# Placing selects, word copies and packs in a panel loop (graph attention and graph convolution, one core)

## The chip, the cores and the metric

One Trainium2 chip, one of its cores. The metric is the time of one execution on the device in microseconds (us). Engines are named as in the profile: PE (TensorE), DVE (VectorE), ACT (ScalarE), POOL (GpSimd), SP (the queue that issues loads).

## The reference

Two graph layers over 4096 nodes with 128 features, each with a residual and a layer norm. `adj` is a 4096 x 4096 matrix of zeros and ones with about two ones in a row.

```python
...
# layer 0: attention over neighbours, 4 heads of 32
mask = (A + eye) > 0
Wh = (H @ W.T).reshape(n, HEADS, D_K)
e = score_l[:, :, None] + score_r.T[None, :, :]
e = where(e >= 0, e, 0.2 * e)
alpha = softmax(where(mask, e, -inf), axis=2)
out = elu(einsum('nhm,mhd->nhd', alpha, Wh))
...
# layer 1: normalised sum over neighbours
A2 = A + 2 * eye
dis = rsqrt(A2.sum(1))
out = relu((A2 * dis[:, None] * dis[None, :]) @ X @ W.T + b)
...
x = layernorm(x + layer0(x, adj))
x = layernorm(x + layer1(x, adj))
```

## The kernel before

`sparse_path` does the work (a general path behind it runs only for matrices that are too dense). The rows are cut into 8 panels of 512, a panel into 4 tiles of 128.

**A panel, q.** SP loads its adjacency, 8 MB, in 8 pieces of 1 MB into the 8 slots of `ring`; a slot is loaded again when PE has packed it (line 336), and at most three loads are under way (line 339). PE packs each slot with 16 small matmuls into words of 16 bits in PSUM (`pack`, line 379, matmuls on 392). ACT copies the packed words to SBUF (`words`, 609). DVE's `find` (790) takes the greatest 16 words of each row with MAX8 (799), turns them into up to 16 column keys, and counts the degree; on the way PE sums degrees to the row's first place in the panel's edge list (`firsts`, 397) and ACT measures distances to it (`distances`, 623). `place` (870) makes 0/1 matrices of the distances, PE spreads the rows' data to edges with them (`hand_out`, 412), ACT copies the result to `edge_data` (678), and `index` (880) forms each edge's row and column. The edges stand in 9 chunks of 128. POOL gathers the table row of each edge's column with 9 indirect DMAs (353).

**The attention of a panel** follows one turn later: `scores` (919) takes each segment's greatest score with two scans over the edges turned into rows (938, 942); PE turns edges to rows and back (`turn_starts`, `turn_best`, `turn_back`, 441 to 455), ACT copies the turned segment starts (`starts_t`, 690, a single buffer). `weigh` (947) waits for the exponentials that ACT makes (684) and multiplies the gathered rows (964, 971). `choose` (320) makes one select matrix for each chunk: one comparison of 128 or 256 columns, on line 323. POOL makes those of chunks 0 to 3 behind its gathers (357, `SHARE` = 4), DVE makes 4 to 8 as the last thing of its turn (`selects`, 915). PE's `add_up` (466) sums the weighted rows with the selects.

**The norm of a panel** follows another turn later: `attend` (977) divides, ACT takes the exponential of the ELU (`elu_exp`, 638), PE brings x into rows (`turn_x`, 457), `moment` (1007) forms mean and variance, ACT the roots (`root_var`, 643). Then ACT writes the scaled rows and stores them (`scale_out`, 650) and writes `hidden` (`hide`, 663).

**The order of the work** is written out by hand for each engine, and each engine works its list in order. A turn q of the loop handles panel q's words and edges, panel q-1's attention and panel q-2's norm. `alternate` (124) takes one step from each of its parts in turn; a step ends at a `yield`, and `settle` waits for the steps marked so far, so that a dependent instruction sees its operand. DVE's turn (1039) is `find`, `place`, `attend` of q-2, `index`, then `moment` of q-2 alternating with `scores` and `weigh` of q-1, then the five `selects`. ACT's turn (669) is `words`, `distances`, the copy of `edge_data`, `elu_exp`, `root_var`, the exponential of the scores, `scale_out`, the copy of `starts_t`, `hide`, the sign count (`count_words`, 617) and `root_degree` (632). PE's turn (517) is the pack of slot 0 of the next panel, `firsts`, slot 1, `hand_out`, `turn_x`, slots 2 and 3, `turn_starts`, `turn_best`, `turn_back`, slots 4 to 7, `add_up` of q-1.

After eight turns two more drain the older panels. Then the second layer begins: POOL gathers 72 chunks of scaled rows (366) and PE sums them, panel by panel.

Of the kernel before, what the change touches and what calls it, by code (L numbers as in the profile page):

```python
# [14 lines left out]
P = 128  # L15
# [28 lines left out]
SHARE = 4  # L44
# [100 lines left out]

def sparse_path(nc, flag, table_rows, scaled_rows, consts, line, x_rows, x_cols, adj_cols, w0, w0_t, a_l, a_r, w1_t,
# [4 lines left out]
    with ExitStack() as ctx:  # L151
# [76 lines left out]
        starts_t = sb("starts_t", [SEGS, LONG])  # L228
# [65 lines left out]
        share_ready, select_ready = sem("share_ready"), sem("select_ready")  # L294
# [49 lines left out]
        def _(pool):  # L344
            pool.wait_ge(table_stored, 16 * PIECES)
            for q in range(PANELS):
# [10 lines left out]
                for c in range(SHARE):  # L357
                    choose(nc.gpsimd, select[:, half, c, :], c, edge_data[:, half, c, ROW:ROW + 1], share_ready)
# [13 lines left out]
        def _(pe):  # L372
# [84 lines left out]
            def turn_x(q):  # L457

                wait(pe, moments_ready, TILES * q)
                for j in range(TILES):  # L460
                    t = TILES * q + j
                    ins = nc.tensor.matmul(ps_x[:, j * D:(j + 1) * D], lhsT=x_t[:, t * P:(t + 1) * P],
                                           rhs=cst[:, C_IDENT:C_IDENT + P], start=True, stop=True)
                ins.then_inc(x_turned, 1)

            def add_up(q):

                half = q % 2
                pe.wait_ge(select_ready, (CHUNKS - SHARE) * (q + 1))
                wait(pe, share_ready, SHARE * (q + 1))  # L470
# [46 lines left out]
            for q in range(PANELS + 2):  # L517
# [7 lines left out]
                if q < PANELS:  # L525
                    for k in (2, 3):
                        pack(q + 1, k)
                    turn_starts(q)
                if q == PANELS:
# [5 lines left out]
                if 1 <= q <= PANELS:  # L535
                    turn_best(q - 1)
                    turn_back(q - 1)
                if q < PANELS:
                    for k in (4, 5, 6, 7):
# [39 lines left out]
        def _(act):  # L579
# [88 lines left out]

            for q in range(PANELS + 2):
                if q < PANELS:  # L670
                    words(q)
# [860 lines left out]
```

## Time and profile before

| | us |
|---|---|
| median of 3 runs | 382.38 (382.31 to 387.32) |
| the profiled execution | 383.17 |
| its span in the trace | 381.1 |
| DVE busy | 223.1 |
| PE busy | 216.3 |
| POOL busy | 168.7 |
| ACT busy | 121.6 |

The span is what the trace covers; 2.1 us of the execution lie around it. The rows below carry times in us from the span's start. A group's mean is in nanoseconds. "[2.98 <-ACT ...]" behind a row says how long the engine stood idle before it and whose work ended that.

### The profile page before, as it was taken

To read this page: it belongs to the slowest core of one execution; us is meant where nothing else is said; L and a number is where in the kernel's file an instruction comes from. 1 tells how busy PE (TensorE), PEld (TensorE's weight loads), DVE (VectorE), ACT (ScalarE), POOL (GpSimd) and SP (SyncE) were. 2 spreads that over 40 slices of the span, in tenths; PEclk is the share of its full clock that TensorE was granted. 3 is DMA by queue.
4 is the path that set the end of the run, shared out by engine and by line. 5 is a ranking of instruction groups with operands and counts; after the bars stand their busy time and mean duration, and the time that the engine had idled before them with its cause. 6 is when DMAs were issued, how large, how long until landed. Compare 5 with 4: busy or idle time off the path is not lost.

```text
span 381.1 us, 6521 instructions
## 1 busy us (share of the span) xinstructions
PE 216.3 (57%) x2275; PEld 179.9 (47%) x2280; DVE 223.1 (59%) x1062; ACT 121.6 (32%) x301; POOL 168.7 (44%) x180
## 2 busy tenths in 40 slices
PE   6672232485745736826917624672547785967830
PEld 2661231475645735816817624641335564645620
DVE  0211836789869789599698688456505262563330
ACT  3231221233333513612622523342404143324211
POOL 0000057074660751733814805700577777777700
PEclk9995555556585585565655655798579698799885
DMA  6999999999999999997951201200122323322211
GB/s 217 432 407 423 422 423 391 417 406 399 415 412 426 421 408 372 382 385 301 401 218 24 73 1 32 63 28 1 41 55 52 80 78 83 84 76 60 77 37 33
DMA packets 21769, 86.27 MB, mean 226 GB/s; under 512 B 4066, under 2 KB 8675, under 8 KB 13539
## 3 DMA queue, kind: packets, MB, share of 16 engines
q1 hardware_dynamic: 9938, 69.44, 44.7%
q0 software_dynamic: 4608, 9.74, 10.0%
q10 hardware_dynamic: 7186, 6.62, 5.1%
q8 instruction: 20, 0.33, 0.3%
q14 instruction: 17, 0.14, 0.1%
HBM read 79.36 MB, written 6.42 MB: 225 GB/s over the span
## 4 chain that ended last, share of the span: by engine, by line
DVE 37%; POOL 18%; DMA 16%; issue 10%; ACT 9%; PE 6%; SPq 1%; ACTq 0%; POOLq 0%; DVEq 0%
POOL s_ring L366 18%; DMA s_ring<-adj_cols 14%; DVE s_top L799 3%; PE s_ps_att L476 3%; ACT s_scaled L656 3%; DVE s_power L805 2%; DVE s_spread L876 2%; ACT s_hidden L666 2%; DVE s_att L1003 2%; ACT s_sign L620 1%; DVE s_rest_keys L843 1%; DVE s_top L817 1%; DVE s_att L995 1%; DVE s_stats L1022 1%; DVE s_att_exp L1013 1%
## 5 line engine op out<-in xcount | busy, mean ns | idle before, releaser
L353 POOL DMA_INDIRECT s_gathered<-table_rows,s_all_idx x72 | 70.7, 983 | 147.4 <-DVE s_all_idx L906 115.6
L366 POOL DMA_INDIRECT s_ring<-scaled_rows,s_all_idx x72 | 70.6, 980 | 45.7 <-DMA scaled_rows<-s_scaled 24.1
L476 PE MATMUL s_ps_att<-s_gathered,s_select 128*128 128x136 f32 x240 | 46.4, 378 | 4.0 <-DVE s_gathered L971 4.0
L476 PEld LDWEIGHTS s_ps_att<-s_gathered,s_select 128*128 128x128 f32 x240 | 45.1, 282 | 4.8 <-issue 4.8
L572 PE MATMUL s_ps_att<-s_ring 128*128 128x256 f32 (+1 forms) x144 | 31.9, 373 | 20.1 <-DMA s_ring<-scaled_rows,s_all_idx 20.1
L392 PE MATMUL s_ps_words<-s_pack_w,s_ring 128*128 128x8 bf16 x1024 | 33.0, 168 | 16.4 <-DMA s_ring<-adj_cols 16.3
L1083 DVE SCALAR_TENSOR_TENSOR s_att<-s_ps_seg,s_dis,s_bias_sb 128x128 f32<-128x128 f32 x32 | 9.0, 344 | 55.1 <-PE s_ps_seg L551 55.1
L392 PEld LDWEIGHTS s_ps_words<-s_pack_w,s_ring 128*128 128x128 bf16 x1024 | 30.7, 103 | 22.3 <-DMA s_ring<-adj_cols 19.0
L629 ACT ACTIVATE s_distance<-s_cst,s_off_middle 128x512 f16<-128x512 f32 (+1 forms) x32 | 19.6, 683 | 61.7 <-DVE s_off_middle L847 61.7
L572 PEld LDWEIGHTS s_ps_att<-s_ring 128*128 128x128 f32 x144 | 25.3, 203 | 29.0 <-DMA s_ring<-scaled_rows,s_all_idx 26.2
L799 DVE MAX8 s_top<-s_words_sb 128x8 f32<-128x128 f32 x64 | 13.1, 278 | 34.7 <-ACT s_words_sb L614 34.7
L420 PE MATMUL s_ps_edge<-s_row_data,s_spread 128*128 128x26 bf16 x120 | 10.6, 183 | 34.2 <-DVE s_spread L876 34.2
L323 POOL TENSOR_SCALAR s_select<-s_cst,s_edge_data 128x256 f32<-128x256 f32 (+1 forms) x32 | 27.2, 864 | 0.3
L420 PEld LDWEIGHTS s_ps_edge<-s_row_data,s_spread 128*128 128x128 bf16 x120 | 9.8, 104 | 34.8 <-DVE s_spread L876 34.8
L484 PE MATMUL s_ps_words<-s_row_data,s_ones_w 128*128 128x512 bf16 x77 | 21.3, 426 | 0.9 <-issue 0.8
L323 DVE TENSOR_SCALAR s_ring<-s_cst,s_all_row 128x256 f32<-128x256 f32 (+1 forms) x72 | 19.0, 342 | 0.0
L562 PE MATMUL s_ps_att<-s_two_ident,s_scaled 128*128 128x128 f32 x64 | 12.0, 350 | 11.6 <-ACT s_scaled L707 11.6
L401 PE MATMUL s_ps_first<-s_degree_w,s_before_w 128*128 128x4 bf16 x8 | 1.5, 184 | 29.9 <-DVE s_degree_w L832 29.9
L728 ACT ACTIVATE s_agg_cols<-s_ps_att 128x512 f32<-128x512 f32 x8 | 4.8, 597 | 38.1 <-PE s_ps_att L572 38.1
L562 PEld LDWEIGHTS s_ps_att<-s_two_ident,s_scaled 128*128 128x128 f32 x64 | 11.2, 262 | 11.8 <-ACT s_scaled L707 11.8
L401 PEld LDWEIGHTS s_ps_first<-s_degree_w,s_before_w 128*128 128x128 bf16 x8 | 0.8, 103 | 30.6 <-DVE s_degree_w L832 30.6
L614 ACT ACTIVATE s_words_sb<-s_ps_words 128x512 f32<-128x512 f32 x16 | 8.6, 588 | 19.6 <-PE s_ps_words L392 19.6
(169 smaller groups left out, 494.2 us busy)
## 6 DMA issues: line engine op xcount, KB each, us to landing
s_ring<-adj_cols SPq DMA_DIRECT2D x64, 1024.0 KB, 8.6
table_rows<-s_table ACTq DMA_DIRECT2D x4, 544.0 KB, 16.4
s_x_t<-x_cols SPq DMA_DIRECT2D x4, 512.0 KB, 8.3
scaled_rows<-s_scaled ACTq DMA_DIRECT2D x8, 256.0 KB, 5.7
out<-s_result ACTq DMA_DIRECT2D x8, 256.0 KB, 2.5
s_gathered<-table_rows,s_all_idx POOLq DMA_INDIRECT x72
s_ring<-scaled_rows,s_all_idx POOLq DMA_INDIRECT x72, 2.6
s_cst<-consts SPq DMA_DIRECT2D x1, 212.5 KB, 2.8
```

Source lines behind the costliest of these rows:

```text
L323: eng.tensor_scalar(out_cols[:, 0:hi - lo], cst[:, C_ROWS + lo:C_ROWS + hi], row, None, ALU.is_equal)\
L353: pool.indirect_dma_start(out=gathered[:, half, c, :], out_offset=None, in_=table_rows, in_offset=bass.IndirectOffsetOnAxis(ap=all_idx[:, ...
L366: pool.indirect_dma_start(out=rows2[:, q, c, :], out_offset=None, in_=scaled_rows, in_offset=bass.IndirectOffsetOnAxis(ap=all_idx[:, q, c: ...
L392: ins = nc.tensor.matmul(ps_words[:, j, w:w + BWORDS], lhsT=values[:, b, j * P:(j + 1) * P, 1], rhs=pack_w[:], start=False, stop=True, ski ...
L420: nc.tensor.matmul(edge_out[:, c, :], lhsT=rows, rhs=row_data[:, t, 0:TAKEN], start=(j == TILES_OF[c][0]), stop=True, skip_group_check=True)
L476: ins = nc.tensor.matmul(att_out[:, j // 2, j % 2, :], lhsT=select_cols(half, c, j), rhs=gathered[:, half, c, :], start=(c == WINDOW[j][0] ...
L484: nc.tensor.matmul(ps_words[:, 0:2, :].rearrange("p j w -> p (j w)"), lhsT=ones_w[:], rhs=row_data[:].rearrange("p t s -> p (t s)")[:, 0:B ...
L562: nc.tensor.matmul(out_cols[:, j * P:(j + 1) * P], lhsT=scaled[:, half, j, :], rhs=two_ident[:], start=(j == 0), stop=True, skip_group_che ...
L572: ins = nc.tensor.matmul(out_cols[:, cols], lhsT=rows2[:, q, c, :], rhs=select2[:, q % SELECTS, c, 0:len(TILES_OF[c]) * P], start=False, s ...
L629: nc.scalar.activation(distance[:, j, 0:(hi - lo) * P], cst[:, C_EDGES + lo * P:C_EDGES + hi * P], ACT.Abs, bias=off_middle[:, j:j + 1]).t ...
L656: nc.scalar.activation(scaled[:, half, j, :], att[:, half, j, :], ACT.Identity, scale=rstd_dis[:, j:j + 1], bias=off_mean_dis[:, j:j + 1])\
L799: nc.vector.max(top[:, 0, j, 8 * s:8 * s + 8], words_sb[:, j, s * WORDS // 2:(s + 1) * WORDS // 2]).then_inc(words_read, 1)
```

## The change

All nine selects of a panel go to DVE: four of them are taken one by one into the steps of the alternation that ends a turn, beginning at its sixth round, and the other five into the next turn's `find` (behind the last panel: into `attend`). ACT copies the next panel's words behind the exponential of the scores, ahead of `scale_out` and `hide`; the copy of segment starts, the sign count and the degree roots come ahead of that exponential. The segment starts get two buffers. PE packs slot 4 behind `turn_starts` and slot 5 behind `turn_best`. `turn_x` uses the transpose operation. The checks of the input (`judge`) are a function now, at their old place in the order.

```diff
-SHARE = 4
+def some(part, steps):
+    for _ in range(steps):
+        yield next(part, None)
...
-        starts_t = sb("starts_t", [SEGS, LONG])
+        starts_t = sb("starts_t", [SEGS, 2, LONG])
...
# POOL
-                for c in range(SHARE):
-                    choose(nc.gpsimd, select[:, half, c, :], c, edge_data[:, half, c, ROW:ROW + 1], share_ready)
...
# PE
-                    ins = nc.tensor.matmul(ps_x[:, j * D:(j + 1) * D], lhsT=x_t[:, t * P:(t + 1) * P],
-                                           rhs=cst[:, C_IDENT:C_IDENT + P], start=True, stop=True)
+                    ins = nc.tensor.transpose(ps_x[:, j * D:(j + 1) * D], x_t[:, t * P:(t + 1) * P],
+                                              cst[:, C_IDENT:C_IDENT + P])
...
-                pe.wait_ge(select_ready, (CHUNKS - SHARE) * (q + 1))
-                wait(pe, share_ready, SHARE * (q + 1))
+                pe.wait_ge(select_ready, CHUNKS * (q + 1))
...
                     turn_starts(q)
+                    pack(q + 1, 4)
...
                     turn_best(q - 1)
+                if q < PANELS:
+                    pack(q + 1, 5)
+                if 1 <= q <= PANELS:
                     turn_back(q - 1)
                 if q < PANELS:
-                    for k in (4, 5, 6, 7):
+                    for k in (6, 7):
                         pack(q + 1, k)
...
# ACT
+            words(0)
             for q in range(PANELS + 2):
                 if q < PANELS:
-                    words(q)
                     distances(q)
...
-                    wait(act, share_ready, SHARE * (q - 1))
...
                     root_var(q - 2)
+                if q < PANELS:
+                    act.wait_ge(starts_turned, q + 1)
+                    wait(act, scanned, q - 1)
+                    nc.scalar.activation(starts_t[:, q % 2, :], starts_out, ACT.Copy).then_inc(starts_saved, 1)
+                    count_words(q)
+                    root_degree(q)
                 if 1 <= q <= PANELS:
                     act.wait_ge(score_ready, q)
                     nc.scalar.activation(prob[:], score[:], ACT.Exp).then_inc(score_exp, 1)
+                if q + 1 < PANELS:
+                    words(q + 1)
                 if q >= 2:
                     scale_out(q - 2)
-                if q < PANELS:
-                    act.wait_ge(starts_turned, q + 1)
-                    wait(act, scanned, q)
-                    nc.scalar.activation(starts_t[:], starts_out, ACT.Copy).then_inc(starts_saved, 1)
-                if q >= 2:
                     hide(q - 2)
-                if q < PANELS:
-                    count_words(q)
-                    root_degree(q)
...
# DVE
             def selects(q):
-                for c in range(SHARE, CHUNKS):
+                for c in range(CHUNKS):
                     choose(nc.vector, select[:, q % 2, c, :], c, edge_data[:, q % 2, c, ROW:ROW + 1], select_ready)
+                    yield
...
+            chosen = iter(())
             for q in range(PANELS + 2):
+                normed = moment(q - 2) if q >= 2 else iter(())
+                scored = in_turn(scores(q - 1), weigh(q - 1)) if 1 <= q <= PANELS else iter(())
                 if q < PANELS:
-                    alternate(find(q))
+                    alternate(find(q), chosen)
                     place(q)
-                if q >= 2:
-                    alternate(attend(q - 2))
-                if q < PANELS:
+                    if q >= 2:
+                        alternate(attend(q - 2))
                     alternate(index(q))
...
-                alternate(*([moment(q - 2)] if q >= 2 else []),
-                          *([in_turn(scores(q - 1), weigh(q - 1))] if 1 <= q <= PANELS else []))
-                if q < PANELS:
-                    selects(q)
+                    chosen = selects(q)
+                    alternate(normed, scored, later(5, some(chosen, 4)))
+                else:
+                    alternate(attend(q - 2), chosen)
+                    if q == PANELS:
+                        judge()
+                    alternate(normed, scored)
```

## Rows read from the trace of the kernel before

**Rows 1.** The page: the span, and the chain that ended last by engine.
```profile
span 381.1 us, 6521 instructions
...
DVE 37%; POOL 18%; DMA 16%; issue 10%; ACT 9%; PE 6%; SPq 1%; ACTq 0%; POOLq 0%; DVEq 0%
```

**Rows 2.** The chain in order of time: start, us, what; word copies of panels 3 and 7.
```profile
107.25 0.59 ACT s_words_sb L614
...
213.99 0.59 ACT s_words_sb L614
```

**Rows 3.** Timeline of DVE, panel 4's turn: start, us, instruction, [idle before].
```profile
161.36 1.65 DVE L799 MAX8 s_top<-s_words_sb 128x8 f32<-128x128 f32 x8 [2.98 <-ACT s_words_sb L614]
163.04 0.84 DVE L805 TENSOR_SCALAR s_power<-s_top 128x64 int32<-128x64 int32 x1
...
166.04 0.23 DVE L817 TENSOR_TENSOR s_top<-s_top,s_power 128x64 f32<-128x64 f32 x1
166.30 0.20 DVE L805 TENSOR_SCALAR s_power<-s_top 128x64 int32<-128x64 int32 x1
166.41 0.18 DVE L807 TENSOR_SCALAR s_exponent<-s_top 128x64 int32<-128x64 int32 x1
...
171.47 1.11 DVE L876 TENSOR_SCALAR s_spread<-s_distance,s_degree 128x384 bf16<-128x384 f16 x4
...
176.77 0.69 DVE L1013 SCALAR_TENSOR_TENSOR s_att_exp<-s_att_exp,s_ps_x 128x512 f32<-128x512 f32 x1
...
182.06 0.23 DVE L964 TENSOR_TENSOR s_gathered<-s_prob,s_counts 128x72 f32<-128x72 f32 x1 [0.33 <-ACT s_prob L684]
...
183.74 1.32 DVE L323 TENSOR_SCALAR s_select<-s_cst,s_edge_data 128x256 f32<-128x256 f32 x5
```

**Rows 4.** Timeline of ACT, the end of the same turn.
```profile
180.33 0.21 ACT L648 ACTIVATE s_rstd<-s_log_var 128x4 f32<-128x4 f32 x1
181.76 0.26 ACT L684 ACTIVATE s_prob<-s_score 128x72 f32<-128x72 f32 x1 [1.22 <-DVE s_score L959]
...
184.02 0.30 ACT L690 ACTIVATE s_starts_t<-s_ps_first 36x160 f32<-36x160 f32 x1 [0.46 <-ACT s_scaled L656]
...
185.76 1.14 ACT L620 ACTIVATE s_sign<-s_words_sb,s_eps 128x1024 bf16<-128x1024 f32 x1
...
187.32 1.07 ACT L614 ACTIVATE s_words_sb<-s_ps_words 128x512 f32<-128x512 f32 x2
```

**Rows 5.** Timeline of PE: last packs of panels 2, 3 and 5.
```profile
80.35 0.59 PE L392 MATMUL s_ps_words<-s_pack_w,s_ring 128*128 128x8 bf16 x16 [0.67 <-DMA s_ring<-adj_cols]
...
102.74 0.59 PE L392 MATMUL s_ps_words<-s_pack_w,s_ring 128*128 128x8 bf16 x16 [0.46 <-DMA s_ring<-adj_cols]
...
180.93 1.87 PE L392 MATMUL s_ps_words<-s_pack_w,s_ring 128*128 128x8 bf16 x64
```

**Rows 6.** Timeline of POOL: the selects of one panel and a gather of the next.
```profile
162.04 3.35 POOL L323 TENSOR_SCALAR s_select<-s_cst,s_edge_data 128x128 f32<-128x128 f32 x4
...
184.00 0.95 POOL L353 DMA_INDIRECT s_gathered<-table_rows,s_all_idx  x1 [0.30 <-issue]
```

**Rows 7.** Timeline of DVE, panel 0: the first row of `find` and the one behind it.
```profile
36.82 1.65 DVE L799 MAX8 s_top<-s_words_sb 128x8 f32<-128x128 f32 x8 [10.91 <-ACT s_words_sb L614]
...
45.49 1.11 DVE L876 TENSOR_SCALAR s_spread<-s_distance,s_degree 128x384 bf16<-128x384 f16 x4
```

**Rows 8.** Two stretches: length, busy us (instructions) of each engine, PEclk, DMA share, GB/s.
```profile
107.00:134.00 27.00, 15.76 (x235) 14.49 (x234) 21.74 (x105) 10.40 (x27) 12.60 (x14) 0.62 1.02 421
134.00:160.60 26.60, 15.45 (x232) 14.18 (x231) 21.84 (x105) 9.95 (x24) 11.81 (x14) 0.62 1.00 388
```

**Rows 9.** The tile of the selects: DVE's instructions, least, median and greatest ns.
```profile
L323 DVE TENSOR_SCALAR s_select<-s_cst,s_edge_data x40: 281/347/474, 50.3 to 238.4; 128x256 f32<-128x256 f32 x24, 128x128 f32<-128x128 f32 x16
```

**Rows 10.** Timelines of PE and DVE in the turn after the last panel.
```profile
236.74 6.72 PE L476 MATMUL s_ps_att<-s_gathered,s_select 128*128 128x136 f32 x30 [2.03 <-DVE s_gathered L971]
...
243.50 0.17 DVE L989 TENSOR_TENSOR s_quotient<-s_ps_att,s_alone 128x16 f32<-128x16 f32 x1 [4.72 <-PE s_ps_att L476]
```

More of the change, by code:

```diff
@@ L143, in in_turn, with some_now @@
         yield from part
+def some(part, steps):
+    for _ in range(steps):
+        yield next(part, None)
+def some_now(part, steps):
+    for _ in range(steps):
+        next(part, None)
 def sparse_path(nc, flag, table_rows, scaled_rows, consts, line, x_rows, x_cols, adj_cols, w0, w0_t, a_l, a_r, w1_t,
@@ L293, in sparse_path @@
         vec_score, vec_weight = sem("vec_score"), sem("vec_weight")
-        share_ready, select_ready = sem("share_ready"), sem("select_ready")
+        select_ready = sem("select_ready")
         best_ready, best_turned, scanned, seg_back = (sem("best_ready"), sem("best_turned"), sem("scanned"),
@@ L937, in scores @@
                 dve.wait_ge(best_turned, q + 1)
-                mark(nc.vector.tensor_tensor_scan(so_far[:, 0:LONG - 1], starts_t[:, 0:LONG - 1],
+                mark(nc.vector.tensor_tensor_scan(so_far[:, 0:LONG - 1], starts_t[:, half, 0:LONG - 1],
                                                   seg_out[:, 0:LONG - 1], -FAR, ALU.add, ALU.max))
@@ L941, in scores @@
                 settle()
-                nc.vector.tensor_tensor_scan(greatest[:, LONG - 2:HALO - 1:-1], starts_t[:, LONG - 1:HALO:-1],
+                nc.vector.tensor_tensor_scan(greatest[:, LONG - 2:HALO - 1:-1], starts_t[:, half, LONG - 1:HALO:-1],
                                              so_far[:, LONG - 2:HALO - 1:-1], -FAR, ALU.add, ALU.max)\
@@ L1037, in moment, with judge @@
                     .then_inc(mean_ready, 1)
+            def judge():
+                mark, settle = running(dve, vec_flag)
+                cut = [bad[:, k * BLOCKS:(k + 1) * BLOCKS] for k in range(3)]
+                over, missed = (bad[:, 3 * BLOCKS + k * PANELS:3 * BLOCKS + (k + 1) * PANELS] for k in range(2))
+                dve.wait_ge(words_signed, PANELS)
+                mark(nc.vector.tensor_scalar(cut[0], degree[:], float(SLOTS), None, ALU.is_gt),
+                     nc.vector.tensor_tensor(cut[1], first[:], cst[:, C_LOW:C_HIGH], ALU.is_lt),
+                     nc.vector.tensor_tensor(cut[2], behind[:], cst[:, C_HIGH:C_ROWS], ALU.is_gt),
+                     nc.vector.tensor_scalar(over, left_over[:], UNIT, None, ALU.is_ge),
+                     nc.vector.tensor_scalar(found[:], found[:], 2.0, -float(TILES * WORDS), ALU.mult, ALU.add))
+                settle()
+                mark(nc.vector.tensor_tensor(missed, found[:], signs[:], ALU.not_equal))
+                settle()
+                nc.vector.tensor_reduce(bad_row[:], bad[:], AX_X, ALU.add).then_inc(bad_ready, 1)
@@ L1046, in _ @@
                     alternate(index(q))
-                if q == PANELS:
-                    mark, settle = running(dve, vec_flag)
-                    cut = [bad[:, k * BLOCKS:(k + 1) * BLOCKS] for k in range(3)]
-                    over, missed = (bad[:, 3 * BLOCKS + k * PANELS:3 * BLOCKS + (k + 1) * PANELS] for k in range(2))
-                    dve.wait_ge(words_signed, PANELS)
-                    mark(nc.vector.tensor_scalar(cut[0], degree[:], float(SLOTS), None, ALU.is_gt),
-                         nc.vector.tensor_tensor(cut[1], first[:], cst[:, C_LOW:C_HIGH], ALU.is_lt),
-                         nc.vector.tensor_tensor(cut[2], behind[:], cst[:, C_HIGH:C_ROWS], ALU.is_gt),
-                         nc.vector.tensor_scalar(over, left_over[:], UNIT, None, ALU.is_ge),
-                         nc.vector.tensor_scalar(found[:], found[:], 2.0, -float(TILES * WORDS), ALU.mult, ALU.add))
-                    settle()
-                    mark(nc.vector.tensor_tensor(missed, found[:], signs[:], ALU.not_equal))
-                    settle()
-                    nc.vector.tensor_reduce(bad_row[:], bad[:], AX_X, ALU.add).then_inc(bad_ready, 1)
```

## Prediction

> **What bounds the kernel now.** I read the page first: the span is 381.1 us, and the chain of work that ended last lies 37% on DVE and 18% on POOL [rows 1]. The POOL part is the second layer's row gathers, which begin after the eight panels and which the change doesn't touch. So the question is how long the panels take. The chain in order of time answers it: the copy of the packed words (line 614) starts at 107.25 for panel 3 and at 213.99 for panel 7 [rows 2], four panels in 106.74 us, 26.69 us each. This is the loop that the change works on.
>
> What fills the 26.69 us is seen in DVE's timeline of panel 4's turn [rows 3]. `find` runs from 161.36 to 171.47, then `place`, `attend` and `index` up to 176.77, then `moment` alternating with `scores` and `weigh`; the exponentiated scores are used at 182.06, and five selects start at 183.74 and end at 185.06. Then DVE has nothing to do for 2.98 us: it waits for the words of the next panel. ACT's timeline tells why [rows 4]: the copy at 187.32 stands behind the scaling, `hide`, the sign count (185.76) and the degree roots, though PE had begun the last four packs at 180.93 and needed 1.87 us for them [rows 5], to 182.8. The words lay ready for 4.5 us.
>
> Two more bounds matter. First, POOL: its four selects of a panel ran from 162.04 for 3.35 us [rows 6], inside `find`. There L805 took 0.84 us, and 0.20 us when it came again at 166.30 [rows 3]. Panel 0, whose `find` had no POOL select beside it, needed 8.67 us (36.82 to 45.49) [rows 7], against 10.11. Second, the loads. The last load of panel 2 let its pack go at 80.35 and that of panel 3 at 102.74 [rows 5], 22.39 us apart; from 107 to 134 us the DMA engines were busy throughout, at 421 GB/s [rows 8]. A panel moves 8 x 1.049 MB of adjacency, 0.63 MB of gathered rows and 0.26 MB of scaled rows, 9.28 MB, or 22.0 us at 421 GB/s. So no loop can be shorter than about 22.0 to 22.4 us while loads last; up to panel 3 they already set the pace.
>
> **The change, part by part.**
>
> *Words ahead of scaling.* On ACT the copy now stands behind the exponential of the scores and ahead of `scale_out` and `hide`. The wait of 2.98 us at `find` goes, if nothing else holds it: the last pack would end near 181.9 (two packs instead of four behind `turn_back`, so 0.93 us less of the 1.87 [rows 5]) and ACT is free after the exponential. What is late next is DVE itself. `scale_out` and `hide` come about a microsecond later (one copy of words, 1.07 us [rows 4]); nobody waits for them but the store of scaled rows, which only decides after the last panel, where no words are left. If ACT is held by words whose loads are late, that is the loads' bound and no new one.
>
> *Sign count, degree roots and starts ahead of the exponential.* This is the price. ACT ends the variance root with the instruction at 180.33, and the next one can start some 0.1 us behind it, at 180.44 (the rows of ACT overlap by as much). The copy of starts takes 0.30 us; from the sign count to the words copy of before are 187.32 - 185.76 = 1.56 us, the roots included [rows 4]. So the exponential starts near 182.30 instead of 181.76, 0.54 us late, and DVE's product at 182.06 with it. The bounds are 0 (ACT started these earlier) and 1.86 us (nothing of them beside DVE's work); the rows give the middle. The second buffer of starts lets the copy go before the scan of the older panel; in the row of 184.02 it was ACT that came late, not the buffer, so of itself it is worth nothing.
>
> *All selects on DVE.* POOL's four go, and with them the stretched `find`: 10.11 - 8.67 = 1.44 us a panel gained. DVE gets one select of 128 columns and three of 256. A select of DVE took 281 ns at the least and 347 ns in the median [rows 9]; I take 0.28 for 128 columns and 0.35 for 256. Two neighbours on DVE overlap by 0.1 us when they don't depend on each other (L805 and L807 start 0.11 apart, L805 lasting 0.20) and not at all when the second waits for the first (L817 at 166.04 lasts 0.23, L805 starts at 166.30) [rows 3]. So a select put between two dependent steps adds its time less some 0.22 us: 0.13 for 256 columns, 0.06 for 128. Elsewhere it adds its time less 0.1: 0.25 and 0.18. From below this is 0 each (all in gaps), from above the full 0.35.
>
> Following the new order: of the four early selects the first two come before the exponential's result, within the 0.54 us that I have already charged; the third stands ahead of a dependent step (0.13), the fourth between two independent products (0.25). Of the five in the next `find`, the first stands between two maxima (0.25), two more of 256 and two of 128 columns ahead of dependent steps (2 x 0.13 + 2 x 0.06). That is 0.38 and 0.63 us. The five selects at the end of the panel go.
>
> *Packs between the transposes, transposes by the transpose operation.* Eight packs stay eight. Pack 4 stands ahead of `turn_best` and pack 5 ahead of `turn_back`, in gaps where PE waited for DVE. Both wait for their load, and behind them in PE's queue the scans' inputs wait. Loads 4 and 5 land three and two loads ahead of the last, 8.4 and 5.6 us at 22.4 / 8 = 2.8 us each; at the shortest loop the last lands some 1.4 us before the next `find`, so load 5 lands 7.0 us before it, and `turn_back`, which ran just ahead of the packs of 180.93, lies about 4 us ahead of the end of DVE's work at 185.06. I cost it at nothing; from the rows it could cost the loads' interval of 2.8 us if they came one later. The transposes of x are shorter or longer by at most their few microseconds; the product that reads them at 176.77 has waited for DVE, and I cost them at nothing.
>
> **The sum.** DVE's loop becomes: `find` 8.67 + 0.63; `place` to `index` 5.30 (171.47 to 176.77); to the product with the exponential 5.29 (to 182.06) + 0.54; from there to the end of the weighting 1.68 (to 183.74) + 0.38. That is 22.49 us. The loads want 22.0 to 22.4. With two loops so near each other neither runs without waiting for the other now and then; I take 22.8 us, 0.3 over DVE's sum, a choice and no row.
>
> Panel 2's words stay bound by the load that let the pack go at 80.35; its pack and copy lead to a `find` at 81.7 (0.6 us to the copy, 0.73 from a copy to `find`, as 187.32 stands to 161.36 + 26.69). Five loops on, panel 7's `find` starts at 81.7 + 5 x 22.8 = 195.7. Before it was 213.99 + 0.73 = 214.7. The gain there is 19.0 us.
>
> Behind it two panels drain. `add_up` of panel 6 started at 236.74 and took 6.7 us, and DVE waited 4.72 us for it [rows 10]. In panel 7's turn `find` is 0.8 us shorter and the products 0.7 us later, so `add_up` comes as before. But five selects that stood in this idle stretch now alternate with `attend`: 3 x 0.13 + 2 x 0.18 = 0.75 us, of which I count 0.6, as POOL's selects no longer run beside. The gathers behind keep their length. So the profiled execution, 383.17 us (381.1 and 2.1 around it), falls by 18.4 to 364.8. The median of the runs lies 0.8 lower than this execution; the forecast is 364.0.
>
> **Rivals.**
>
> *The loads set the loop.* Between 134 and 160.6 us the engines were as busy, but moved 388 GB/s [rows 8]; 9.28 MB then take 23.9 us, panel 7 starts at 201.2, and the time is 382.4 - 13.5 + 0.6 = 369.5. For it: the share was 1.02 there. Against it: part of that fall is loads that waited for free slots of the ring, and 421 GB/s stood just before. The Trainium skill, page SBUF — State Buffer, section "A bandwidth-pool intuition that's wrong (but worth ruling out)", gives about 358 GB/s between HBM and a core; by that a panel would take an estimated 25.9 us and the time would be near 379.5. This case's 421 GB/s disagrees with it, and I give it 0.01, inside the loads' 0.12.
>
> *Nothing is hidden between dependent steps.* All nine selects cost 0.35 us: 3.15 instead of 1.01, and the loop is 24.6 us. Panel 7 starts at 204.7, the drain loses another microsecond, the time is 374.0. For it: five selects in a row took 1.32 us, about 0.26 each, so they are no small change to DVE. Against it: the overlaps above.
>
> *The words come no earlier.* If some wait keeps the copy where it was, only POOL's 0.8 us net a panel are gained, some 4 us: 378. The packs ended 4.5 us before the copy, which speaks against it.
>
> *Selects and gathers get into each other's way: slower.* All nine selects now stand in the stretch in which POOL writes its nine gathers (0.95 us each, from `index` on). If a gather holds a DVE select as POOL's select held L805, 0.84 instead of 0.20, each pays 0.64: 5.8 us, a loop of 28.3 us, panel 7's start at 223, and a time of 391. It decides from 0.43 us a select, where the 3.9 us gained are gone. The Trainium skill has the rule for it (SBUF — State Buffer, section "SBUF: two separate sides"): DVE and GpSimd share a pair of ports that one instruction holds whole, the other blocks. Against it stands a row: the five selects from 183.74 ran beside the gather of 184.00, which took 0.95 us [rows 3, 6], and took 1.32 us together.
>
> **How the numbers follow.** The forecast's case has 0.73; loads as the loop 0.12; nothing hidden 0.08; words no earlier 0.04; selects against gathers 0.03. The forecast's own range is 361 to 367.5: a loop of 22.1 us (loads alone) gives 360.5, and one of 23.4 367. To the other cases it goes on to 372. Two per cent, about what a measurement of this kernel can tell from no change, is 7.6 us, that is 374.7. Faster: the forecast, the loads and half of the unhidden case, 0.89; within: the other half and the late words, 0.08; slower 0.03.
>
> **What would show it.** Right: DVE's wait for words gone or under a microsecond from panel 4 on; L805 at 0.2 us each time; word copies 22.5 to 23 us apart from panel 3 on; a wait of DVE for the exponential of about half a microsecond; POOL with gathers only; the same 90 us of gathers behind. Wrong: packs on PE that wait for loads in every panel, with DMA busy throughout to 190 us, would mean that the loads are the loop; selects of 0.5 us and more beside gathers would mean the ports; a `turn_back` behind a waiting pack 5 would mean that the order on PE costs what I put at nothing.

## The result and the profile after

The changed kernel took 366.65 us in the median of 4 runs (364.08 to 370.15), the kernel before 384.23 us beside it (382.31 to 387.32): a ratio of 0.951, interval 0.941 to 0.962. A repeat gave 366.34 us in 6 runs (365.38 to 367.27), ratio 0.956, interval 0.952 to 0.960. Forecast were 364.0 us and a range of 360.5 to 372.0, so the prediction holds, 2.6 us above its middle; the kernel before, too, was 1.9 us slower beside it than the 382.38 us from which the forecast was made. The profile shown here is the repeat's, an execution of 365.89 us, near the median.

| stretch of the span, us | before | after | difference | forecast |
|---|---|---|---|---|
| to panel 7's `find` | 214.72 | 195.47 | -19.25 | -19.0 |
| from there to the last store of scaled rows | 52.72 | 53.79 | +1.07 | +0.6 |
| from there to the end of the span | 113.66 | 114.54 | +0.88 | 0 |
| span | 381.1 | 363.8 | -17.3 | -18.4 |

The page of the changed kernel, its span and the chain that ended last by engine:

```profile
span 363.8 us, 6447 instructions
...
DMA 54%; POOL 19%; DVE 9%; issue 7%; PE 5%; ACT 3%; SPq 1%; POOLq 0%; DVEq 0%; ACTq 0%
```

Against [rows 1] DVE's 37% have become 9%, and DMA's 16% are 54%: the chain now follows loads of adjacency. DVE has not become idle; the chain takes the releaser that came last. The windows of two panels of the loop (length, busy us of each engine, PEclk, DMA share, GB/s), as in [rows 8]:

```profile
125.30:148.50 23.20, 15.02 (x229) 13.63 (x228) 21.52 (x112) 10.08 (x24) 9.25 (x10) 0.65 1.01 403
148.50:171.80 23.30, 15.23 (x229) 13.87 (x229) 21.30 (x111) 10.08 (x24) 10.02 (x10) 0.57 1.01 402
```

DVE is busy for 21.3 to 21.5 us of 23.2 and 23.3, and the DMA engines all the time. The next fence is DVE's timeline, the `find` of panels 2 to 4 and then panel 6's turn, as [rows 3]:

```profile
81.35 0.88 DVE L811 MAX8 s_top<-s_words_sb 128x8 f32<-128x128 f32 x4 [1.46 <-ACT s_words_sb L626]
...
103.85 0.86 DVE L811 MAX8 s_top<-s_words_sb 128x8 f32<-128x128 f32 x4
...
126.38 0.86 DVE L811 MAX8 s_top<-s_words_sb 128x8 f32<-128x128 f32 x4
...
172.57 0.87 DVE L811 MAX8 s_top<-s_words_sb 128x8 f32<-128x128 f32 x4 [0.69 <-ACT s_words_sb L626]
...
174.64 0.21 DVE L817 TENSOR_SCALAR s_power<-s_top 128x64 int32<-128x64 int32 x1
...
181.93 1.11 DVE L888 TENSOR_SCALAR s_spread<-s_distance,s_degree 128x384 bf16<-128x384 f16 x4
...
187.23 0.69 DVE L1026 SCALAR_TENSOR_TENSOR s_att_exp<-s_att_exp,s_ps_x 128x512 f32<-128x512 f32 x1
...
192.05 0.23 DVE L972 TENSOR_TENSOR s_score<-s_score,s_shift 128x72 f32<-128x72 f32 x1
192.19 0.41 DVE L334 TENSOR_SCALAR s_select<-s_cst,s_edge_data 128x256 f32<-128x256 f32 x1
192.91 0.23 DVE L977 TENSOR_TENSOR s_gathered<-s_prob,s_counts 128x72 f32<-128x72 f32 x1 [0.31 <-ACT s_prob L702]
...
195.47 0.87 DVE L811 MAX8 s_top<-s_words_sb 128x8 f32<-128x128 f32 x4 [0.37 <-ACT s_words_sb L626]
```

The first two turns of these take 22.50 and 22.53 us and end in no wait; later ones wait for words, 0.69 and 0.37 us here where it was 2.98, and the five from 81.35 to 195.47 take 22.82 us each in the mean. L817, the L805 of before, takes 0.21 us, not 0.84. A select (L334) stands alone between two steps. The exponential is waited for again (0.31). ACT and PE tell what the words themselves wait for, first ACT's timeline at the word copies of panels 2, 3 and 7, then PE's at the last packs of panels 3 to 7:

```profile
80.61 1.09 ACT L626 ACTIVATE s_words_sb<-s_ps_words 128x512 f32<-128x512 f32 x2 [2.92 <-PE s_ps_words L401]
...
102.65 1.09 ACT L626 ACTIVATE s_words_sb<-s_ps_words 128x512 f32<-128x512 f32 x2 [0.94 <-PE s_ps_words L401]
...
194.73 1.09 ACT L626 ACTIVATE s_words_sb<-s_ps_words 128x512 f32<-128x512 f32 x2 [1.85 <-PE s_ps_words L401]
```

```profile
102.02 0.59 PE L401 MATMUL s_ps_words<-s_pack_w,s_ring 128*128 128x8 bf16 x16 [1.19 <-DMA s_ring<-adj_cols]
...
124.71 0.59 PE L401 MATMUL s_ps_words<-s_pack_w,s_ring 128*128 128x8 bf16 x16 [1.36 <-DMA s_ring<-adj_cols]
...
147.91 0.59 PE L401 MATMUL s_ps_words<-s_pack_w,s_ring 128*128 128x8 bf16 x16 [2.02 <-DMA s_ring<-adj_cols]
...
171.20 0.59 PE L401 MATMUL s_ps_words<-s_pack_w,s_ring 128*128 128x8 bf16 x16 [2.43 <-DMA s_ring<-adj_cols]
...
194.11 0.59 PE L401 MATMUL s_ps_words<-s_pack_w,s_ring 128*128 128x8 bf16 x16 [2.11 <-DMA s_ring<-adj_cols]
```

ACT stands ready 1.85 us before panel 7's copy (the 4.5 us in which the words of before lay ready are gone), and PE waits for the last load in every panel, 1.19 to 2.43 us. The copies, too, are (194.73 - 80.61) / 5 = 22.82 us apart. The tile of the selects and the POOL gathers (least, median, greatest ns), as [rows 9]:

```profile
L334 DVE TENSOR_SCALAR s_select<-s_cst,s_edge_data x72: 274/340/417, 50.4 to 226.1; 128x256 f32<-128x256 f32 x48, 128x128 f32<-128x128 f32 x24
...
L364 POOL DMA_INDIRECT s_gathered<-table_rows,s_all_idx x72: 938/944/1847, 51.0 to 220.8; - x72
```

All 72 selects are DVE's. None takes more than 0.42 us, and the median select and the median gather are no longer than before (347 and 944 ns there).

### The profile page after: what moved, and what is told of

The parts are those of the page before. It is cut to its first block, busy times and chain, and to the rows that moved or that the text cites. A ratio compares the mean times of both kernels' runs of the same rounds, so it can differ in the third digit from the quotient of the medians.

```text
span 368.1 us, 6452 instructions
## 1 busy us (share of the span) xinstructions
PE 213.1 (58%) x2248; PEld 174.0 (47%) x2248; DVE 217.9 (59%) x1094; ACT 121.8 (33%) x301; POOL 140.5 (38%) x148
## 4 chain that ended last, share of the span: by engine, by line
DMA 41%; DVE 19%; POOL 19%; issue 8%; PE 6%; ACT 4%; SPq 1%; POOLq 0%; DVEq 0%; ACTq 0%
DMA s_ring<-adj_cols 39%; POOL s_ring L375 19%; PE s_ps_att L484 3%; DVE s_select L334 2%; PE s_ps_words L492 1%; DVE s_top L811 1%; DMA s_ring<-scaled_rows,s_all_idx 1%; ACT s_sign L632 1%; DVE s_att L1016 1%; DVE s_spread L888 1%; DVE s_gathered L984 1%; DVE s_att L1008 1%; DVE s_stats L1035 1%; DVE s_att L1013 1%; DVE s_att_exp L1026 1%
## 5 line engine op out<-in xcount | busy, mean ns | idle before, releaser
L364 POOL DMA_INDIRECT s_gathered<-table_rows,s_all_idx x72 | 69.8, 970 | 152.2 <-DVE s_all_idx L918 132.7
L401 PE MATMUL s_ps_words<-s_pack_w,s_ring 128*128 128x8 bf16 x1024 | 35.2, 168 | 23.5 <-DMA s_ring<-adj_cols 23.4
L401 PEld LDWEIGHTS s_ps_words<-s_pack_w,s_ring 128*128 128x128 bf16 x1024 | 31.8, 103 | 30.1 <-DMA s_ring<-adj_cols 26.4
L641 ACT ACTIVATE s_distance<-s_cst,s_off_middle 128x512 f16<-128x512 f32 (+1 forms) x32 | 19.6, 683 | 43.3 <-DVE s_off_middle L859 43.3
L492 PE MATMUL s_ps_words<-s_row_data,s_ones_w 128*128 128x512 bf16 x82 | 24.2, 450 | 0.0
L334 DVE TENSOR_SCALAR s_select<-s_cst,s_edge_data 128x256 f32<-128x256 f32 (+1 forms) x72 | 23.6, 333 | 0.0
L334 DVE TENSOR_SCALAR s_ring<-s_cst,s_all_row 128x256 f32<-128x256 f32 (+1 forms) x72 | 18.7, 338 | 0.0
L574 PE MATMUL s_ps_att<-s_two_ident,s_scaled 128*128 128x128 f32 x64 | 10.9, 325 | 12.0 <-ACT s_scaled L719 12.0
L574 PEld LDWEIGHTS s_ps_att<-s_two_ident,s_scaled 128*128 128x128 f32 x64 | 10.1, 240 | 12.3 <-ACT s_scaled L719 12.3
L563 PE MATMUL s_ps_seg<-s_w_sb,s_agg_cols 128*128 128x128 f32 x64 | 12.0, 345 | 5.5 <-ACT s_agg_cols L740 5.5
L658 ACT ACTIVATE s_log_var<-s_moments,s_eps 128x4 f32<-128x4 f32 x8 | 2.4, 297 | 36.5 <-DVE s_moments L1040 36.5
```

Source lines behind the costliest of these rows:

```text
L334: eng.tensor_scalar(out_cols[:, 0:hi - lo], cst[:, C_ROWS + lo:C_ROWS + hi], row, None, ALU.is_equal)\
L364: pool.indirect_dma_start(out=gathered[:, half, c, :], out_offset=None, in_=table_rows, in_offset=bass.IndirectOffsetOnAxis(ap=all_idx[:, ...
L401: ins = nc.tensor.matmul(ps_words[:, j, w:w + BWORDS], lhsT=values[:, b, j * P:(j + 1) * P, 1], rhs=pack_w[:], start=False, stop=True, ski ...
L492: nc.tensor.matmul(ps_words[:, 0:2, :].rearrange("p j w -> p (j w)"), lhsT=ones_w[:], rhs=row_data[:].rearrange("p t s -> p (t s)")[:, 0:B ...
L563: ins = nc.tensor.matmul(lin_out[:, j * D:(j + 1) * D], lhsT=agg_cols[:, j * P:(j + 1) * P], rhs=w1_sb[:], start=True, stop=True)
L574: nc.tensor.matmul(out_cols[:, j * P:(j + 1) * P], lhsT=scaled[:, half, j, :], rhs=two_ident[:], start=(j == 0), stop=True, skip_group_che ...
```

## The experiments

Each edit is made to the changed kernel; ratios are to the kernel before. "Loop" is the distance of the word copies: the mean over panels 2 to 7 as above, and where the last three distances agree within 0.05 us, that.

**The changed kernel alone.**

> The changed kernel unaltered, as the measure for the runs beside it. Theory: DVE's work on a panel (22.5 us) and the loads (9.28 MB at about 404 GB/s, 23.0 us) bound the panel loop together; word copies of panels 3 to 7 come 22.6 us apart on average, the time is 364 to 367 us. Rival (the profile of this kernel was a chance): spacing nearer 23.5 or 22.

366.37 us in 4 runs, ratio 0.952 (0.944 to 0.961), loop 22.80 us. This is what the next three are set against.

**Words behind `hide` again.**

```diff
                     nc.scalar.activation(prob[:], score[:], ACT.Exp).then_inc(score_exp, 1)
-                if q + 1 < PANELS:
-                    words(q + 1)
...
                     hide(q - 2)
+                if q + 1 < PANELS:
+                    words(q + 1)
```

> Words copied behind the scaling and hide again, all else as changed. Theory (the place of the copy sets when the next panel can begin): the copy comes about 3.7 us later in each turn, DVE's idle time ahead of its first maximum comes back with 2 to 2.5 us, the loop is 24.8 us, panel 7 starts 11 us later, time 375 to 378. Rival (loads alone set the loop, the place of the copy does not matter): spacing stays at 22.6, time 364 to 367.

374.08 us, ratio 0.977 (0.969 to 0.984), loop 24.50 us, panel 7's `find` at 204.07. DVE's timeline at panel 6's `find`:

```profile
179.57 0.87 DVE L811 MAX8 s_top<-s_words_sb 128x8 f32<-128x128 f32 x4 [2.00 <-ACT s_words_sb L626]
```

The wait is back with 2.00 us, and the loop is 1.7 us longer; 7.7 us of the gain hang on the place of the copy, a little less than expected.

**POOL's four selects again, DVE's five in a row.**

```diff
+                for c in range(SHARE):
+                    choose(nc.gpsimd, select[:, half, c, :], c, edge_data[:, half, c, ROW:ROW + 1], share_ready)
...
-                    chosen = selects(q)
-                    alternate(normed, scored, later(5, some(chosen, 4)))
+                    alternate(normed, scored)
+                    alternate(selects(q))
```

> Four selects on POOL again and DVE's five in a row at the end of its turn, all else as changed. Theory (POOL's selects hold DVE's instructions, and five in a row hide nothing): L805's counterpart takes 0.84 us again where POOL's selects run, find needs 1.4 us more, the loop is 24.0 to 24.5 us, time 371 to 375. Rival (the words' place is the whole gain): spacing 22.6, time 364 to 367.

373.09 us, ratio 0.972 (0.966 to 0.978), loop 24.37 us, panel 7's `find` at 201.81. DVE's timeline of `find`, and POOL's beside it:

```profile
177.47 1.63 DVE L816 MAX8 s_top<-s_words_sb 128x8 f32<-128x128 f32 x8
...
181.69 1.08 DVE L826 TENSOR_SCALAR s_valid<-s_top 128x64 f32<-128x64 f32 x1
...
187.83 1.11 DVE L893 TENSOR_SCALAR s_spread<-s_distance,s_degree 128x384 bf16<-128x384 f16 x4
```

```profile
180.91 3.56 POOL L335 TENSOR_SCALAR s_select<-s_cst,s_edge_data 128x128 f32<-128x128 f32 x4
```

`find` takes 10.36 us (177.47 to 187.83). The stretched row isn't the one that I had watched: the counterpart of L805 stayed between 0.20 and 0.39 us, and L826 took 1.08, because POOL's selects begin 3.4 us into `find` here and 0.7 us into it before [rows 3, 6]. One select of POOL lasts 3.56 / 4 = 0.89 us, and L826 is longer by just that (0.19 in the next experiment). The Trainium skill, page SBUF — State Buffer, section "SBUF: two separate sides", describes such a lock, held for a whole instruction; this row agrees with it.

**All nine selects on DVE, but in a row.**

```diff
-                    chosen = selects(q)
-                    alternate(normed, scored, later(5, some(chosen, 4)))
+                    alternate(normed, scored)
+                    alternate(selects(q))
```

> All nine selects on DVE, but in a row at the end of the turn. Theory (a select between dependent steps costs its time less about 0.2 us): nine in a row take about 2.3 us against 1.0 us on the path when spread, the exponential's wait stands empty again, the loop is 23.6 to 24 us, time 369 to 373. Rival (spreading hides nothing, or loads hide the difference): spacing 22.6 to 23, time 364 to 368.

372.24 us (366.35 to 375.07), ratio 0.972 (0.965 to 0.980), loop 23.69 us and panel 7's `find` at 200.42 in its profile, which is of the shortest run. DVE's timeline:

```profile
174.36 2.45 DVE L334 TENSOR_SCALAR s_select<-s_cst,s_edge_data 128x128 f32<-128x128 f32 x9
176.73 1.63 DVE L811 MAX8 s_top<-s_words_sb 128x8 f32<-128x128 f32 x8
...
185.39 1.11 DVE L888 TENSOR_SCALAR s_spread<-s_distance,s_degree 128x384 bf16<-128x384 f16 x4
```

`find` is 8.66 us, panel 0's 8.67 [rows 7], so the 1.7 us between this and the experiment before are POOL's. The nine in a row hold DVE for 2.37 us (174.36 to 176.73), and DVE waits for no words. In the loop the move from POOL gained 24.37 - 23.69 = 0.68 us and the spreading 23.69 - 22.82 = 0.87, up to panel 7's `find` 1.4 and 5.0 us. So in the loop the move by itself is worth little; it is the spreading that pays. The ratios bear this out (0.972 for both experiments, 0.952 for the changed kernel beside them).

One caution: the profile is of a run of 366.35 us, and the other three took 371.03 to 375.07; what made them longer isn't known. The profiled run, for its part, ends only 0.4 us behind the changed kernel's profile. From panel 7's `find` to the last store of scaled rows it takes 50.54 us for 53.79: no selects stand in `attend`, PE is idle for 3.14 us and not 3.94 ahead of the warming matmuls there (`keep_warm`, see the drain below), and these take 2.97 us and not 4.66. PE's timeline:

```profile
230.74 0.19 PE L540 MATMUL s_ps_first<-s_cst,s_bad_row 128*1 128x1 f32 x2 [3.14 <-DVE s_bad_row L1066]
231.09 2.97 PE L492 MATMUL s_ps_words<-s_row_data,s_ones_w 128*128 128x512 bf16 x13 [0.16 <-issue]
```

In these two profiles the end of the panels takes back most of what the spreading gains in the loop.

**Is it DVE or the loads? Half of each load left out.** Panels 1 to 7 load half of each slot; the words of the other half are stale.

```diff
+                    some_of = LBLOCKS if q == 0 else LBLOCKS // 2
...
-                                 adj_cols[q, :, k * LBLOCKS:(k + 1) * LBLOCKS, :]).then_inc(adj_loaded[k], 16)
+                                 adj_cols[q, :, k * LBLOCKS:k * LBLOCKS + some_of, :]).then_inc(adj_loaded[k], 16)
```

> Panels 1 to 7 load only half of each slot; the other half keeps panel 0's data, so half of the adjacency of these panels is left out. Theory (DVE's work alone would take 22.5 us a panel): once attend is in the turn the copies of words come 22.4 to 22.6 us apart, DVE waits for no words, panel 7 starts earlier mainly because panels 1 and 2 do. Rival (loads alone set the loop): spacing falls to 20 us or less.

357.96 us in one run. Two word copies, and the window between them (columns as above):

```profile
93.31 1.06 ACT L627 ACTIVATE s_words_sb<-s_ps_words 128x512 f32<-128x512 f32 x2
...
183.51 1.07 ACT L627 ACTIVATE s_words_sb<-s_ps_words 128x512 f32<-128x512 f32 x2
```

```profile
93.30:183.50 90.20, 59.50 (x908) 54.15 (x908) 83.45 (x436) 39.87 (x97) 35.55 (x36) 0.61 0.61 200
```

With the DMA share at 0.61, DVE doesn't wait for words in this window, and the loop is 90.20 / 4 = 22.55 us. That is DVE's loop by itself (forecast 22.49). The loads add 0.27 us a panel; the rest of this run's gain lies ahead of panel 3, whose copy comes at 93.31 and not at 102.65.

**Sign count and degree roots ahead of the older panel's variance root**, so that the exponential comes earlier:

```diff
-                    root_var(q - 2)
                 if q < PANELS:
...
+                    count_words(q)
+                    root_degree(q)
...
-                    count_words(q)
-                    root_degree(q)
+                if q >= 2:
+                    root_var(q - 2)
```

> Sign count, degree roots and the copy of starts ahead of the variance root, where ACT waits for DVE's moments; all else as changed. Theory (these cost half a microsecond a panel by making the exponential late, but the loads now set the loop): DVE's wait for the exponential shrinks from 0.3 us beyond its select, DVE's work falls to 22.1 us a panel, spacing stays at 22.5 to 23, time within 1.5 us of the unaltered kernel. Rival (DVE alone sets the loop): spacing 22.1, time 2 us and more lower.

364.88 us in 6 runs (363.57 to 370.62), ratio 0.951 (0.946 to 0.956), against 0.956 (0.952 to 0.960) of the changed kernel beside it: the intervals overlap. DVE's timeline at the exponential:

```profile
192.47 0.23 DVE L973 TENSOR_TENSOR s_score<-s_score,s_shift 128x72 f32<-128x72 f32 x1
193.02 0.23 DVE L978 TENSOR_TENSOR s_gathered<-s_prob,s_counts 128x72 f32<-128x72 f32 x1
```

The wait is gone (0.55 us from one row to the next, 0.87 from L972 to L977 above), yet the word copies of panels 3 and 7 lie as before, 102.69 and 194.68 against 102.65 and 194.73, and `find` of panel 7 at 195.42 against 195.47. What DVE saved it waited for words instead: at the `find` of panels 3 to 7 its waits add up to 2.4 us, and to 1.4 in the changed kernel. DVE's sum became shorter and the loop did not: with full loads, the loads bind.

**Transposes of x as plain matmuls.**

```diff
-                    ins = nc.tensor.transpose(ps_x[:, j * D:(j + 1) * D], x_t[:, t * P:(t + 1) * P],
-                                              cst[:, C_IDENT:C_IDENT + P])
+                    ins = nc.tensor.matmul(ps_x[:, j * D:(j + 1) * D], lhsT=x_t[:, t * P:(t + 1) * P],
+                                           rhs=cst[:, C_IDENT:C_IDENT + P], start=True, stop=True)
```

> turn_x by plain matmuls again, all else as changed. Theory (the transposes cost and gain nothing): copies of words 22.6 to 22.9 us apart, time within 2 us of 366.4; the idle stretch of PE ahead of the warming matmuls is 3.5 us, as turn_x is 0.45 us longer there. Rival (transposes leave PE's clock low, which the warming matmuls then pay): these take 2.97 us whatever stands idle before, time 363 to 364.

366.36 us, ratio 0.954 (0.951 to 0.957). No difference.

**Packs 4 and 5 behind `turn_back` again.**

```diff
-                    pack(q + 1, 4)
...
-                    pack(q + 1, 5)
...
-                    for k in (6, 7):
+                    for k in (4, 5, 6, 7):
```

> Packs 4 and 5 behind turn_back again, all else as changed. Theory (the last pack waits for its load anyway): spacing 22.6 to 23.2, time within 2 us of 366.4. Rival (the packs' new place is what lets the words be early): the copy comes 0.9 us later in each panel, spacing 23.5, time 370.

366.11 us, ratio 0.955 (0.951 to 0.959), loop 22.8 us. No difference either.

**The drain: selects ahead of `attend`.** After the last panel the changed kernel puts five selects into `attend`, and `judge` forms its result `bad_row` later. Here the selects go into the idle stretch again:

```diff
                 else:
-                    alternate(attend(q - 2), chosen)
+                    alternate(chosen)
                     if q == PANELS:
                         judge()
+                    alternate(attend(q - 2))
                     alternate(normed, scored)
```

> The changed kernel with the last panel's five selects and the checks of the input ahead of attend in the turn after the last panel, where DVE waits for add_up. Theory (PE stood idle 3.9 us ahead of its 14 warming matmuls because selects and checks came late, and its clock fell): the matmuls follow turn_x at once, the wait of the first scan (3.2 us in the unaltered kernel beside the earlier runs) goes to under 1 us, attend loses 0.75 us, the drain is 4 to 5 us shorter, time 361 to 363. Rival (the clock of the drain is a chance of the run): the scan still waits 3 us, time 365 to 367.

363.36 us, ratio 0.944 (0.939 to 0.950), beside 0.954 and 0.955 of the two experiments before. PE's timeline shows where the drain lost. First the kernel before:

```profile
247.27 0.19 PE L531 MATMUL s_ps_first<-s_cst,s_bad_row 128*1 128x1 f32 x2 [2.92 <-DVE s_bad_row L1060]
247.62 2.97 PE L484 MATMUL s_ps_words<-s_row_data,s_ones_w 128*128 128x512 bf16 x13 [0.16 <-issue]
```

The changed kernel, and windows over its last two rows here, the first also in parts:

```profile
227.36 0.19 PE L540 MATMUL s_ps_first<-s_cst,s_bad_row 128*1 128x1 f32 x2 [3.94 <-DVE s_bad_row L1066]
227.71 4.66 PE L492 MATMUL s_ps_words<-s_row_data,s_ones_w 128*128 128x512 bf16 x13 [0.16 <-issue]
...
236.55 3.71 PE L484 MATMUL s_ps_att<-s_gathered,s_select 128*128 128x136 f32 x30 [1.05 <-DVE s_gathered L984]
```

```profile
227.71:232.37 4.66, 4.66 (x15) 1.68 (x15) 2.04 (x10) 0.00 (x0) 0.00 (x0) 0.63 0.01 4
227.71:229.00 1.29, 1.29 (x5) 0.54 (x5) 1.29 (x7) 0.00 (x0) 0.00 (x0) 0.78 0.05 13
229.00:230.50 1.50, 1.50 (x5) 0.55 (x4) 0.74 (x4) 0.00 (x0) 0.00 (x0) 0.50 0.00 0
236.55:240.26 3.71, 3.71 (x32) 3.71 (x33) 0.79 (x2) 2.18 (x6) 0.00 (x0) 1.00 0.19 71
```

And this experiment:

```profile
223.71 3.20 PE L492 MATMUL s_ps_words<-s_row_data,s_ones_w 128*128 128x512 bf16 x14
...
230.29 0.41 PE L458 MATMUL s_ps_seg<-s_cst,s_greatest 36*128 36x36 f32 x2 [2.34 <-DVE s_greatest L955]
...
232.73 6.53 PE L484 MATMUL s_ps_att<-s_gathered,s_select 128*128 128x136 f32 x30 [1.06 <-DVE s_gathered L984]
```

```profile
232.73:239.26 6.53, 6.53 (x32) 6.53 (x33) 0.79 (x2) 2.18 (x6) 0.00 (x0) 0.56 0.11 40
```

Warming matmuls (`keep_warm`) work for no result; they are there for PE's clock. The kernel issues fourteen, and where a row counts thirteen the record of one is missing. Thirteen take 2.97 us after an idle stretch of 2.92, and 4.66 after one of 3.94, at a mean granted clock of 0.63: part at 1.2 GHz, part at 2.4. The clock fell when they had begun: it was 0.78 over their first 1.29 us and 0.50 over the next 1.50. `turn_best`, for which the next scan waits, stands behind them in PE's queue. In this experiment the idle stretch is gone and 14 of them take 3.20 us, but the next wait grew to 2.34 us. The four warming matmuls behind that one still ran at 1.00; then PE stood idle for another 1.06 us, and now `add_up` takes 6.53 us at 0.56 instead of 3.71 at 1.00. It still gains 3 us, a little less than expected.

**The same, with ten warming matmuls ahead of that wait**, and the repeat of the changed kernel beside it:

```diff
                 if 1 <= q <= PANELS:
                     turn_best(q - 1)
+                if q == PANELS:
+                    keep_warm(10)
```

> Selects and checks ahead of attend in the turn after the last panel, as in the drain run, and ten more warming matmuls between turn_best and turn_back there. Theory (in the drain run PE stood idle 2.3 us ahead of turn_back, its clock fell, and add_up took 6.5 us instead of 3.7): add_up takes 3.7 us again, the last store of scaled rows is issued 51.9 - 2.8 = 49 us after panel 7's find begins, time 360 to 361. Rival (the clock falls for another reason): add_up stays at 6 us or more, time 363.

> The changed kernel unaltered once more, as the measure for the runs beside it: 364 to 367 us, the warming matmuls slow (over 4 us) behind an idle stretch of PE of 3.9 us.

```profile
227.91 2.33 PE L492 MATMUL s_ps_words<-s_row_data,s_ones_w 128*128 128x512 bf16 x10
...
232.76 3.71 PE L484 MATMUL s_ps_att<-s_gathered,s_select 128*128 128x136 f32 x30 [1.06 <-DVE s_gathered L986]
```

362.18 us in 6 runs (360.88 to 363.98), ratio 0.945 (0.941 to 0.949), against 366.34 us and 0.956 (0.952 to 0.960); 360 to 361 us were expected. `add_up` is back at 3.71 us; from panel 7's `find` (196.48) to the last store (245.47) it takes 48.99 us, 4.8 less than the changed kernel. This kernel and that of the experiment before differ by the ten matmuls alone, and with them `add_up` took 3.71 us for 6.53, here and in the next experiment's profile. So in these profiles it is shown, and not only argued, that PE's idle time there costs its clock. That the ten matmuls make the kernel faster isn't shown: the two ratios, 0.944 and 0.945, are the same, and two of the four runs without them (361.36 and 361.84 us) are as short as these.

**Drain, warming and early count together.**

> The drain with the warming matmuls and the early count together. Theory: as the drain with warming matmuls, less what the early count gives, 359 to 361 us. Rival (they take each other's gain): no better than either alone.

362.13 us in 6 runs (360.55 to 362.86), ratio 0.944 (0.939 to 0.948). No better than without the early count, as the loads would have it, and above the 359 to 361 us expected. These last two beat both kernels.

## Why the prediction was right

**The chain moved as forecast.** Panel 7's `find` was forecast at 195.7 and stands at 195.47. Of the terms of DVE's loop, in the turn shown: `find` 9.36 us (172.57 to 181.93) for 9.30; `place` to `index` 5.30 for 5.30; to the product with the exponential 5.68 (187.23 to 192.91) for 5.83; from there to the end of the weighting 2.2 (192.91 to 194.06 + 1.04) for 2.06. That is 22.5 us, and the loop without loads in its way measured 22.55 for 22.49. The single terms are off by up to 0.15 us and cancel.

**Hidden between dependent steps.** The rival that nothing is hidden gave 24.6 us and falls. The loop of nine selects in a row, 23.69 us, holds 2.37 us of them; without them it is 21.32, so the spread ones cost 22.55 - 21.32 = 1.2 us where 1.01 was forecast. The error is on the side of the rival, and small. Part of the 1.1 us saved is the wait for the exponential, which the first two selects now fill: DVE waited 0.72 us there with the selects in a row and 0.31 with them spread, and up to the product it takes 5.68 us with these two and 5.69 without. The five in `find` cost 9.36 - 8.66 = 0.70 us for the 0.63 forecast, so the last two cost some 0.5 us for 0.38.

**The exponential.** It was to come 0.54 us late. From the scores to the product 0.57 us passed before (181.49 to 182.06) and 0.87 now: 0.30. To win it back is worth nothing that the loop shows.

**Loads: the term that was mis-sized.** "The loads want 22.0 to 22.4" took 421 GB/s from [rows 8]. Measured were 402 and 403 GB/s with the engines as busy, and 9.28 MB / 0.4025 is 23.06 us, near these two turns (23.2 and 23.3). The last loads of panels 3 to 7 let their packs go 22.03, 22.69, 23.20, 23.29 and 22.91 us after that of the panel before: the first two early enough for DVE's own 22.5, the other three not, and over all five the mean is 22.82. So the two bounds didn't only disturb each other: the loads bind, by 0.27 us a panel in the mean, and it is luck that the 0.3 us which I had added by choice is of that size. The sign that I had named for this, packs that wait for loads with DMA busy throughout, did appear, and word copies 22.5 to 23 us apart held in the mean only. That rival was right in its mechanism and too dear (23.9 us, 369.5); the share of 1.02 that I quoted for it belongs to the stretch before, its own has 1.00. The trace of before had a better row for this term, from the stretch where the loads did set the pace (columns as in [rows 8]):

```profile
80.00:103.00 23.00, 16.18 (x240) 14.97 (x241) 21.08 (x107) 7.31 (x19) 13.66 (x15) 0.57 1.01 407
```

At 407 GB/s a panel's loads take 22.8 us. Why the rate is 403 and not 421 GB/s stays open. The Trainium skill has two figures, and the lower one (358 GB/s) falls here; its page HBM Reference, section "Specifications (TRN2)", gives some 425 for a core that streams alone, and 402 to 421 come near that.

**The words no earlier, and the selects against the gathers.** Both fall: the copy's place alone is worth 7.7 us, and the selects, beside the gathers or not, take 340 ns in the median and 417 at most, where that rival had 0.64 us more for each. The stretch is POOL's select against DVE, not POOL's gather.

**Packs and transposes** were put at nothing, and two experiments found nothing.

**The drain.** Forecast +0.6 us, measured +1.07, from four parts. `add_up` of panel 6 ends sooner: 27.54 us after `find` (195.47 to 223.01) for 28.78 (214.72 to 243.50), -1.24. From there to the reduction of `bad_row` it is 4.02 us (to 227.03) for 3.44, +0.58: the selects in `attend`, forecast at 0.6. From the reduction to the scan 5.90 (to 232.93) for 4.21, +1.69: the warming matmuls at the lower clock, which no step of mine had. From the scan on +0.04. I had asked only what the selects cost DVE, not how long PE would idle for them. That the total came near is luck: the -1.24, of which I had forecast nothing, set off most of this. Of it, 0.77 is `add_up` itself, 5.95 us at a granted clock of 0.62 for 6.72 at 0.54, and no run was made on that.

**The second layer** keeps its gathers, 91.04 us long for 91.25. But the tail behind the last of them grew from 19.6 to 20.7 us, nearly all in its eight closing matmuls, 2.08 us at a granted clock of 0.50 for 1.16 at 1.00. In other profiles of these kernels they take either, and no run was made on it; this stays open. By parts, the profiled execution was forecast at 364.8 us and came at 365.9: -0.25 in the loop, +0.47 in the drain, +0.88 behind it.

## What to carry to other kernels

Independent work of 0.3 us costs an engine less when it stands alone between dependent steps than in a row: here nine selects cost 1.2 us for 2.37. Two of them filled a wait that had stood empty and cost nothing; the other seven cost 1.2 us for some 1.8, an estimate (7/9 of 2.37). Once an engine's loop and the load stream differ by a few per cent, ask of each further edit which of the two it shortens; a wait removed from the other moves no end. And when work moves on a stretch that drains, look at how long TensorE idles for it: here it paid 1.7 us for the clock where the work itself cost 0.6.

## What the runs showed that I had not expected

TensorE's granted clock went with idle stretches of a few microseconds inside busy work. Behind stretches of 2.92 and 3.14 us thirteen warming matmuls took 2.97 us; behind 3.93 to 4.13 us thirteen took 4.39 to 4.66 in five profiles and fourteen 4.88 to 5.59 in three more, and behind 3.48 us fourteen took 4.88, where fourteen without such a stretch took 3.20. In another place a stretch of 2.34 us stood ahead of the thirty matmuls of `add_up` when they took 6.53 us instead of 3.71. Ten matmuls put into that stretch, 2.33 us of work whose result nobody reads, brought this back to 3.71.
